# Attention values by token with the probabilities stationary, the shift ahead of them, and maxima taken over TensorE

## The chip, the core and the metric

One core of a Trainium2 chip runs the kernel: TensorE (PE) with its weight loads (PEld), VectorE (DVE), ScalarE (ACT), GpSimd (POOL) and the queue that issues DMAs (SP). The metric is the device time of one launch in microseconds, lower is better.

## The reference, cut to what matters

x is 16 sequences of 128 tokens with 128 features. Six layers follow, each added to x. The first, second and fourth are attentions of 16 heads, 8 columns each:

```python
x = x + _L0_attn_ref(_layernorm(x), ...)            # first: "genetic" scores, causal
x = x + _L0_xattn_ref(_layernorm(x), ctx, ctx, ...)  # second: cross attention, rope
x = x + _L0_ffn_ref(_layernorm(x), ...)              # hidden layer, fake-quantised
x = x + _L1_attn_ref(_layernorm(x), ...)             # fourth: causal attention
x = x + _L1_xattn_ref(ctx, _layernorm(x), mask, ...) # latent cross attention, 8 heads of 64
x = x + _L1_ffn_ref(_layernorm(x), ...)              # 6-bit block quantised linear layer
```

In each of the three attentions `attn = softmax(scores)`, `out = einsum('bhqk,bhkd->bhqd', attn, V)` and the result is projected by `Wo`. The hidden layer quantises by one scale for the whole activation, `sigmoid(clip) * max|x| / 127`, once for its input and once for its hidden activation, so it needs two maxima over everything.

## The kernel before, in words

The kernel is a raw program: each engine has its own instruction list, ordered by hand, and semaphores join them. It runs in stages: `prologue`, `first_attention`, `cross_attention`, `hidden_layer`, `causal_attention`, `latent_attention`. In an attention stage the loop counter u counts units; a unit is half the heads (8) of one sample, so a sample c takes two units, and each engine does, in unit u, pieces of several samples that lie apart in the pipeline (B = 16 samples, NU = 32 units).

Scores are made twice: in `pair` (L397) unit u+1's scores with queries on the partitions go into `sA`, and unit u's with keys on the partitions into `sB`. DVE takes row maxima of `sA` (`maxima`, L1287), splits them into two bf16 parts in `mm_hl`, PE turns them (last matmul of `pair`, into M[2]), ACT copies them to `mT_sb` (`shift_row`, L756), PE subtracts them from `sB` (`shift`, L430), and ACT takes the exponential into `probs` (`exps`, L762). On PE the order in a unit is: `pair` with the maxima turned; in an even unit `pv`, in an odd one the transposes of inputs; then `shift`; then, in an odd unit, the next sample's projections and last `project` of the sample before.

Values (`values`, L349): the value rows `vz`, padded with zeros to 32 columns per head, are the stationary operand, the probabilities (keys on partitions, 128 queries) are streamed, four heads of a group add into 32 partitions of `OB`, four groups side by side. Denominators (`dens`, L355) are made in the same way with `izero` (ones and zeros) in place of `vz`. The result stands by feature, 128 x 128, and so do the denominators. `quotient` (L1232) takes the reciprocal of 128 x 128 and multiplies; `oT` is what `project` (L445) loads. In the first attention, values run in odd units and denominators in even ones (L373, L387), and POOL masks the probabilities (L975). fp32 products are two matmul instructions each in the trace; all matmuls that go through the helper `put` have its line, L269.

In `hidden_layer` DVE reduces to one column per partition, POOL's `partition_all_reduce` (L1032, L1036) finds the maximum over the partitions, and DVE makes the scales (L1333, L1348).

## Time and profile before

| | |
|---|---|
| time, median of 3 runs | 939.49 us (938.42 to 939.61) |
| the profiled execution | 938.34 us, span 936.6 us |
| PE busy | 745.7 us (80%), weight loads 470.4 (50%) |
| DVE / ACT / POOL busy | 629.8 (67%) / 380.1 (41%) / 368.1 (39%) |
| chain that ended last | PE 59%, DVE 19%, issue 8%, POOL 8%, ACT 4% |
| granted PE clock, mean | 0.906 of full speed |

Busy time is what an engine's instructions cover; the rest of the span it waits. The chain is followed back from the last instruction to what released each step. The clock has two levels, 1.2 GHz (0.50) and 2.4 GHz (1.00). The stages lie about at 42 to 195 (first attention), 195 to 352 (cross), 352 to 396 (hidden layer), 396 to 572 (causal) and after that the latent attention with the last layer.

### The profile page before, as it was taken

The page shows a single profiled execution, that of the slowest core. Times are in us where ns is not written, and L with a number is a line of the kernel's source. Part 1 is how long each engine was busy: PE and PEld are TensorE (multiplying, and loading weights), DVE is VectorE, ACT ScalarE, POOL GpSimd, SP SyncE. Part 2 cuts the span into 40 slices and gives each one's busy share as a digit, 9 for nine tenths or more (in the row PEclk, how much of TensorE's full clock was granted, in tenths as well). Part 3 has the DMA queues.
Part 4 walks back from the last instruction along what each step waited for, and adds up shares of the span by engine and source line. Part 5 has one row for each costly group of instructions (what it writes and reads, how often), then busy time and mean ns, then how long its engine had stood idle before and what let it go on. Part 6 is the DMA issues. An engine that isn't in the chain of part 4 may idle for free.

```text
span 936.6 us, 20104 instructions
## 1 busy us (share of the span) xinstructions
PE 745.7 (80%) x7898; PEld 470.4 (50%) x7942; DVE 629.8 (67%) x1453; ACT 380.1 (41%) x724; POOL 368.1 (39%) x573
## 2 busy tenths in 40 slices
PE   4399999868888862348989886889989989998984
PEld 3145556445555541124545442566656656666663
DVE  5857999856888742547898763367676676776644
ACT  1256565313334322303333333455555554555520
POOL 6236666542444314275565321322322322332221
PEclk9999999878999975559999997899999999999965
DMA  8000000000000000000000000000000000000000
GB/s 258 0 1 3 2 2 2 2 1 2 2 1 3 1 1 0 0 1 2 2 2 2 2 2 0 1 2 4 4 5 4 7 4 4 5 4 5 5 3 9
DMA packets 8639, 8.36 MB, mean 9 GB/s; under 512 B 1185, under 2 KB 7265, under 8 KB 8546
## 3 DMA queue, kind: packets, MB, share of 16 engines
q1 hardware_dynamic: 8546, 7.08, 2.5%
q8 instruction: 64, 1.05, 0.5%
q14 instruction: 29, 0.24, 0.1%
HBM read 6.03 MB, written 1.05 MB: 8 GB/s over the span
## 4 chain that ended last, share of the span: by engine, by line
PE 59%; DVE 19%; issue 8%; POOL 8%; ACT 4%; DMA 0%; SPq 0%; POOLq 0%; DVEq 0%; ACTq 0%
PE sA L269 18%; PE M L269 15%; PE OB L269 13%; PE sB L269 10%; POOL zz L999 3%; ACT probs L768 3%; DVE lmx L1385 2%; DVE f L1132 1%; PE M L615 1%; DVE f6s L1130 1%; DVE big L1265 1%; DVE stats L1145 1%; POOL rs L941 1%; DVE rden L1234 1%; DVE lrow L1400 1%
## 5 line engine op out<-in xcount | busy, mean ns | idle before, releaser
L1290 DVE TENSOR_REDUCE mx<-sA 128x8 f32<-128x1024 f32 x64 | 78.4, 1225 | 44.4 <-PE sA L269 42.5
L269 PE MATMUL sA<-zz,qk 32*128 32x512 f32 x256 | 76.8, 673 | 22.6 <-ACT probs L768 17.7
L768 ACT ACTIVATE probs<-sB 128x1024 f32<-128x1024 f32 x64 | 65.6, 1024 | 65.8 <-PE sB L269 64.6
L1087 POOL TENSOR_TENSOR big<-big,lr 128x512 f32<-128x512 f32 x48 | 48.7, 1043 | 89.7 <-ACT lr L868 89.7
L937 POOL TENSOR_SCALAR rs<-mom 128x1 f32<-128x1 f32 (+1 forms) x100 | 19.4, 194 | 151.8 <-DVE mom L1146 144.1
L269 PE MATMUL sB<-zz,qk 32*128 32x512 f32 x256 | 75.4, 662 | 1.1 <-ACT probs L768 1.1
L999 POOL TENSOR_TENSOR zz<-qk,head_sb 128x512 f32<-128x512 f32 x64 | 65.3, 1042 | 17.4 <-ACT qk L825 16.1
L269 PE MATMUL M<-lwkv,xcT 128*128 128x512 f32 x128 | 70.5, 635 | 0.0
L1385 DVE TENSOR_REDUCE lmx<-sA 128x4 f32<-128x1024 f32 x32 | 39.2, 1225 | 40.8 <-PE sA L269 40.8
L760 ACT ACTIVATE mT_sb<-M 64x128 bf16<-64x128 f32 x64 | 17.4, 272 | 106.1 <-PE M L269 106.1
L941 POOL TENSOR_TENSOR rs<-rs,col_sb 128x1 f32<-128x1 f32 (+1 forms) x100 | 57.0, 570 | 8.3
L269 PE MATMUL OB<-probs,vz 128*32 128x128 f32 x1536 | 55.0, 287 | 4.9 <-DVE oT L1236 3.7
L269 PE MATMUL OB<-probs,izero 128*32 128x128 f32 x1536 | 54.3, 285 | 0.0
L1234 DVE RECIPROCAL rden<-OB 128x128 f32<-128x128 f32 x48 | 45.7, 951 | 12.0 <-PE OB L269 12.0
L1149 DVE TENSOR_SCALAR xn_all<-x_res,mom,rs 128x128 f32<-128x128 f32 x80 | 43.8, 570 | 12.6 <-POOL rs L941 12.6
L975 POOL TENSOR_SCALAR_AFFINE_SELECT probs<-probs 128x1024 f32<-128x1024 f32 x32 | 35.0, 1095 | 34.2 <-ACT probs L752 34.0
L752 ACT ACTIVATE probs<-big 128x1024 f32<-128x1024 f32 x32 | 33.7, 1055 | 34.9 <-DVE big L1265 34.9
L269 PEld LDWEIGHTS OB<-probs,vz 128*32 128x32 f32 x1536 | 42.5, 114 | 10.5 <-issue 5.0
L1265 DVE SCALAR_TENSOR_TENSOR big<-big,sB 128x1024 f32<-128x1024 f32 x32 | 38.9, 1216 | 12.4 <-PE sB L269 12.4
L269 PEld LDWEIGHTS OB<-probs,izero 128*32 128x32 f32 x1536 | 44.4, 115 | 3.8 <-issue 1.7
L269 PE MATMUL sA<-wide_sb,identb 128*128 128x512 bf16 x86 | 31.0, 403 | 18.1 <-POOL zz L999 12.0
L269 PEld LDWEIGHTS sA<-zz,qk 32*128 32x128 f32 x256 | 21.2, 194 | 41.6 <-issue 34.8
(276 smaller groups left out, 1846.2 us busy)
## 6 DMA issues: line engine op xcount, KB each, us to landing
x_res<-x_dram SPq DMA_DIRECT2D x4, 256.0 KB, 3.3
out_dram<-x_res SPq DMA_DIRECT2D x16, 64.0 KB, 1.5
wide_sb<-wide_in_dram SPq DMA_DIRECT2D x1, 640.0 KB, 4.9
lwkv<-l_wkv_dram SPq DMA_DIRECT2D x1, 512.0 KB
sqx_sb<-sq_x_dram SPq DMA_DIRECT2D x1, 384.0 KB, 5.3
rope_sb<-rope_in_dram SPq DMA_DIRECT2D x1, 320.0 KB, 6.4
sqd_sb<-sq_d_dram SPq DMA_DIRECT2D x1, 256.0 KB
lwq<-l_wq_dram SPq DMA_DIRECT2D x1, 256.0 KB
```

Of the source, the lines that this page charges most:

```text
L269: return nc.tensor.matmul(dst, lhsT, rhs_, start=start, stop=stop, skip_group_check=True)
L752: a(half_of(probs[c % 3], u), half_of(tt[c % 4], u), ACT.Exp, scale=0.25).then_inc(s_("a_P"), 1)
L768: a(half_of(probs[c % 3], u), sB[:, :].rearrange("p (h t) -> p h t", t=T), ACT.Exp, scale=SCALE)\
L941: p.tensor_tensor(dst[1], dst[0], half, ALU.pow).then_inc(s_(done), 1)
L975: p.affine_select(out=part, in_=part, compare_op=ALU.is_ge, fill=0.0, base=0, pattern=[[0, 8], [1, T]], channel_multiplier=-1).then_inc(s_ ...
L999: p.tensor_tensor(qkz[f % 2][:, i, :, :], repeated(qk[f % 2][:, i, :], GH), spanned(head_of, T), ALU.mult).then_inc(s_(ph + "_qkz"), 1)
L1087: p.tensor_tensor(qkn[n % 2][:, k, :].rearrange("p (h e) -> p h e", e=LD), qkr[n % 2][:, k, :].rearrange("p (h e) -> p h e", e=LD), spanne ...
L1149: return v.tensor_scalar(dst, src, mv, r, ALU.subtract, ALU.mult)
L1234: link(v.reciprocal(rden[:, :], OB[:, T:2 * T]))
L1265: v.scalar_tensor_tensor(w, w, 1.0, sB[:, :], ALU.add, ALU.mult).then_inc(s_("a_W"), 1)
L1290: v.tensor_reduce(mx[hf][:, :], sA[:, :].rearrange("p (h t) -> p h t", t=T), AX.X, ALU.max)\
L1385: v.tensor_reduce(lmx[w][:, :], sA[:, :].rearrange("p (m k) -> p m k", k=2 * T), AX.X, ALU.max)\
```

## The change

- **Values by token.** The probabilities of a head (128 keys x 128 queries, fp32) are now the stationary operand and `v9`, the value rows with a column of ones behind each head's 8, is streamed: 9 columns a head. `OB` holds, by token, 16 x 9 columns; the ninth is the denominator. `izero`, `vz` and `dens` go. The reciprocal is 128 x 16; `quotient` writes `otok` by token; PE transposes it (`turn_out`) and ACT copies it to `oT` (`out_rows`); then the projection as before. In the first attention, heads 0 to 7 run in the odd unit and 8 to 15 in the even one.
- **Order.** In cross and causal attention PE does `shift` right after `pair`, ahead of `pv`, and the maxima of unit u+1 are turned at the end of unit u (`turn_max`). ACT does the exponentials first in a unit and the turned maxima last. In the causal attention `project` stands ahead of the next sample's query, key and value products; in the cross attention between its query and key products and its value product.
- **Maxima.** Both of POOL's reductions are replaced by `whole_max`: PE transposes the column, DVE reduces 128 numbers on one partition, PE multiplies the result by a row of ones.

```diff
-            def values(ph, c):
-                for i in range(GH):
-                    for g in range(G):
-                        put(OB[rows32(g), 0:T], vz[c % 3][:, g, 32 * i:32 * i + 32], probs[c % 3][:, GH * g + i, :],
-                            start=i == 0, stop=i == GH - 1)
-
-            def dens(ph, c):
-                for i in range(GH):
-                    for g in range(G):
-                        last = put(OB[rows32(g), T:2 * T], izero[:, 32 * i:32 * i + 32], probs[c % 3][:, GH * g + i, :],
-                                   start=i == 0, stop=i == GH - 1)
-                last.then_inc(s_(ph + "_pv"), 1)
+            def values(c, unit):
+
+                for h in range(8 * unit, 8 * unit + 8):
+                    last = put(OV[:, h, :], probs[c % 3][:, h, :], v9[c % 3][:, h, :])
+                return last
+
+            def turn_out(ph, c, free, n):
+                pe_until.wait_ge(ph + "_oq", c + 1)
+                pe_until.wait_ge(ph + "_oT", c)
+                pe_until.wait_ge(free, n)
+                transpose(OT, otok[c % 2][:, :], ident[:, :]).then_inc(s_(ph + "_oc"), 1)
 
...
-                            dens("a", (u - 4) // 2)
+                            values((u - 4) // 2, 1).then_inc(s_("a_pv"), 1)
...
+                            turn_out("a", c, "a_abT", min((u + 9) // 2, B))
...
-                if on_t:
-                    hf = u % 2
-                    pe_until.wait_ge(ph + "_mm", u + 1)
-                    if u == 0:
-                        pe_until.wait_ge(*before[2])
-                    put(M[2][rows64(hf), 0:T], mm_hl[:, rows64(hf)], identb[:, :]).then_inc(s_(ph + "_mT"), 1)
+
+            def turn_max(ph, u, before):
+
+                pe_until.wait_ge(ph + "_mm", u + 1)
+                if u == 0:
+                    pe_until.wait_ge(*before)
+                put(M[2][rows64(u % 2), 0:T], mm_hl[:, rows64(u % 2)], identb[:, :]).then_inc(s_(ph + "_mT"), 1)
 
...
-                values(ph, c)
-                dens(ph, c)
+                values(c, 0)
+                values(c, 1).then_inc(s_(ph + "_pv"), 1)
 
             def project(ph, c, w):
                 pe_until.wait_ge(ph + "_oT", c + 1)
-                put(OB[:, 2 * T:3 * T], oT[c % 2][:, :], SQ[w]).then_inc(s_(ph + "_wo"), 1)
+                pe_until.wait_ge(ph + "_x", c)
+                put(OW, oT[c % 2][:, :], SQ[w]).then_inc(s_(ph + "_wo"), 1)
 
                 for u in range(-5, NU + 4):
-                    pair("x", u, False, (("a_T", NU), ("a_W", NU), ("a_x", B)))
+                    pair("x", u, False, (("a_T", NU), ("a_W", NU)))
+                    if 0 <= u < NU:
+                        shift("x", u)
                     if u % 2 == 0:
                         c = (u - 2) // 2
                         if 0 <= c < B:
                             if c == 0:
-                                pe_until.wait_ge("a_oT", B)
+                                pe_until.wait_ge("a_oq", B)
                             pv("x", c)
                     else:
                         f = (u + 5) // 2
                         if 0 <= f < B:
                             if f == 0:
-                                pe_until.wait_ge("a_abT", B)
+                                pe_until.wait_ge("a_oT", B)
                             pe_until.wait_ge("a_xn", f + 1)
                             pe_until.wait_ge("x_vz", f - 1)
                             pe_until.wait_ge("x_xcT", f)
                             transpose(M[0][:, 0:T], xn_all[:, f, :], ident[:, :])
                             transpose(M[0][:, T:2 * T], ctx[:, f, :], ident[:, :]).then_inc(s_("x_T"), 1)
-                    if 0 <= u < NU:
-                        shift("x", u)
-                    if u % 2:
+                        c = (u - 3) // 2
+                        if 0 <= c < B:
+                            turn_out("x", c, "x_vz", min((u + 3) // 2, B))
                         f = (u + 3) // 2
                         if 0 <= f < B:
                             pe_until.wait_ge("x_xcT", f + 1)
...
                             last.then_inc(s_("x_qk"), 1)
+                        c = (u - 3) // 2
+                        if 0 <= c < B:
+                            project("x", c, "x0_o")
+                        if 0 <= f < B:
                             pe_until.wait_ge("x_xcT", min(f + 2, B))
+                            pe_until.wait_ge("x_oT", (u - 3) // 2 + 1)
                             put(M[0][:, 2 * T:3 * T], xcT[f % 2][:, 1, :], SQ["x0_v"]).then_inc(s_("x_v"), 1)
-                        c = (u - 3) // 2
-                        if 0 <= c < B:
-                            project("x", c, "x0_o")
+                    if 0 <= u + 1 < NU:
+                        turn_max("x", u + 1, ("a_x", B))
+
+            def whole_max(bank, col, ready, row, top, done):
+                pe_until.wait_ge(ready, 1)
+                transpose(bank[0:1, 0:128], col, ident[:, :]).then_inc(s_(row), 1)
+                pe_until.wait_ge(top, 1)
+                put(bank[:, 128:129], ones[0:1, :], top_sb[:, :]).then_inc(s_(done), 1)
 
...
-                    pair("d", u, True, (("b_h", G * CH), ("b_h", G * CH), ("b_h", G * CH)))
+                    pair("d", u, True, (("b_h", G * CH), ("b_h", G * CH)))
+                    if 0 <= u < NU:
+                        shift("d", u)
...
+                        c = (u - 3) // 2
+                        if 0 <= c < B:
+                            turn_out("d", c, "d_vz", min((u + 3) // 2, B))
+                            project("d", c, "a1_o")
...
+            def out_rows(ph, c):
+                act_until.wait_ge(ph + "_oc", c + 1)
+                act_until.wait_ge(ph + "_wo", c - 1)
+                a(oT[c % 2][:, :], OT, ACT.Copy).then_inc(s_(ph + "_oT"), 1)
...
             def cross_attention():
-                for u in range(-5, NU):
+                for u in range(-5, NU + 4):
                     if 0 <= u < NU:
-                        shift_row("x", u)
-                    f = (u + 5) // 2
+                        exps("x", u, "a_pv")
+                    c, f = (u - 3) // 2, (u + 5) // 2
+                    if u % 2 and 0 <= c < B:
+                        act_until.wait_ge("x_oc", c + 1)
                     if u % 2 and 0 <= f < B:
                         act_until.wait_ge("x_T", f + 1)
                         act_until.wait_ge("x_v", f - 1)
                         a(xcT[f % 2][:, :, :], M[0][:, 0:2 * T].rearrange("p (i t) -> p i t", i=2), ACT.Copy)\
                             .then_inc(s_("x_xcT"), 1)
-                    if 0 <= u < NU:
-                        exps("x", u, "a_pv")
+                    if u % 2 and 0 <= c < B:
+                        out_rows("x", c)
                     f = (u + 3) // 2
                     if u % 2 and 0 <= f < B:
                         value_rows("x", f, M[0][:, 2 * T:3 * T], "a_pv")
+                    if 0 <= u + 1 < NU:
+                        shift_row("x", u + 1)
 
...
                 dve_until.wait_ge(ph + "_pv", c + 1)
-                link(v.reciprocal(rden[:, :], OB[:, T:2 * T]))
-                dve_until.wait_ge(ph + "_wo", c - 1)
-                v.tensor_tensor(oT[c % 2][:, :], OB[:, 0:T], rden[:, :], ALU.mult).then_inc(s_(ph + "_oT"), 1)
+                link(v.reciprocal(rden[:, :], OV[:, :, HD]))
+                dve_until.wait_ge(ph + "_oc", c - 1)
+                v.tensor_tensor(by_head(otok[c % 2][:, :]), OV[:, :, 0:HD], spanned(rden[:, :], HD), ALU.mult)\
+                 .then_inc(s_(ph + "_oq"), 1)
 
...
+            def whole_max(bank, row, top, done):
+
+                dve_until.wait_ge(row, 1)
+                v.tensor_reduce(top_sb[:, :], bank[0:1, 0:128], AX.X, ALU.max).then_inc(s_(top), 1)
+                dve_until.wait_ge(done, 1)
```

Not shown: the causal attention on ACT is changed as the cross attention is; `v9` is set to ones at the start in place of the zeros of `vz`; the waits on `OB` and `M[0]` follow the new readers; `OV`, `OW`, `OT` name the parts of the banks that hold the values by token, the projection and the turned values.

## Rows read from the trace of the kernel before

**Rows 1.** Stage table: stretch, its us, busy us (instructions) of each engine, PEclk.
```profile
100.00:150.00 50.00, 48.43 (x783) 30.25 (x791) 45.54 (x86) 30.86 (x45) 33.36 (x44) 1.00 0.01 2
220.00:300.00 80.00, 67.90 (x1051) 44.21 (x1051) 65.55 (x134) 32.27 (x59) 31.79 (x46) 1.00 0.01 2
430.00:540.00 110.00, 100.37 (x1402) 56.68 (x1410) 94.08 (x194) 39.88 (x84) 61.79 (x104) 1.00 0.01 2
```

**Rows 2.** Timeline, first attention, PE: start us, us, what [idle before <-releaser].
```profile
130.60 0.49 PE L269 MATMUL M<-sqa_sb,oT 128*128 128x128 f32 x2
...
133.35 1.08 PE L269 MATMUL OB<-probs,izero 128*32 128x128 f32 x32
...
134.36 0.49 PE L269 MATMUL M<-sqa_sb,xnT 128*128 128x128 f32 x2
...
138.66 0.49 PE L269 MATMUL M<-sqa_sb,oT 128*128 128x128 f32 x2
```

**Rows 3.** Timeline, cross attention, PE, one sample from turned maxima to turned maxima.
```profile
250.90 0.24 PE L269 MATMUL M<-identb,mm_hl 128*64 128x128 bf16 x1
...
251.07 1.08 PE L269 MATMUL OB<-probs,vz 128*32 128x128 f32 x32
...
252.96 0.40 PE L269 MATMUL sB<-mT_sb,wide_sb 32*128 32x128 bf16 x8
...
254.56 0.66 PE L269 MATMUL sA<-zz,qk 32*128 32x512 f32 x1 [1.21 <-ACT probs L768]
...
259.17 0.24 PE L269 MATMUL M<-identb,mm_hl 128*64 128x128 bf16 x1
```

**Rows 4.** Timeline, causal attention, PE and weight loads, one sample.
```profile
476.01 0.24 PE L269 MATMUL M<-identb,mm_hl 128*64 128x128 bf16 x1
...
479.03 0.11 PEld L269 LDWEIGHTS sA<-wide_sb,identb 128*128 128x128 bf16 x2 [0.74 <-POOL zz L999]
...
479.58 0.11 PEld L269 LDWEIGHTS sB<-wide_sb,identb 128*128 128x128 bf16 x2 [0.44 <-ACT probs L768]
...
485.22 0.24 PE L269 MATMUL M<-identb,mm_hl 128*64 128x128 bf16 x1
```

**Rows 5.** Latent values on the timeline, then load groups (busy us, mean ns of one).
```profile
765.03 1.90 PE L269 MATMUL OB<-xnT,probs 128*128 128x65 f32 x16
766.76 1.08 PE L269 MATMUL M<-lwkv,xcT 128*128 128x512 f32 x2
...
L269 PEld LDWEIGHTS OB<-probs,izero 128*32 128x32 f32 x1536 | 44.4, 115 | 3.8 <-issue 1.7
L269 PEld LDWEIGHTS OB<-ghat,probs 128*128 128x128 f32 x256 | 31.0, 198 | 1.2 <-issue 1.2
L597 PEld LDWEIGHTS M<-ident,big 128*128 128x128 f32 x192 | 21.6, 147 | 16.1 <-issue 12.1 <-ACT xnT L851 3.4 <-POOL big L1087 0.5
```

**Rows 6.** Timeline, hidden layer and behind it: scales made, POOL's next step.
```profile
357.33 0.21 DVE L1333 TENSOR_SCALAR sc<-sc 128x1 f32<-128x1 f32 x1 [5.20 <-POOL sc L1032]
...
364.10 1.03 POOL L1024 TENSOR_TENSOR lrow<-xn_all,sc 128x512 f32<-128x512 f32 x1 [6.81 <-issue]
...
387.38 0.21 DVE L1348 TENSOR_SCALAR sc<-sc 128x1 f32<-128x1 f32 x1 [0.55 <-POOL sc L1036]
...
394.87 0.82 POOL L1051 TENSOR_TENSOR lrow<-big,sc 128x384 f32<-128x384 f32 x1 [6.80 <-issue]
```

**Rows 7.** Groups by line and form: busy us, mean ns of one.
```profile
L1234 DVE RECIPROCAL rden<-OB 128x128 f32<-128x128 f32 x48 | 45.7, 951 | 12.0 <-PE OB L269 12.0
L1398 DVE RECIPROCAL lden<-OB 128x4 f32<-128x4 f32 x32 | 5.7, 179 | 24.5 <-PE OB L269 24.5
L776 ACT ACTIVATE vz<-M 128x128 f32<-128x128 f32 x32 | 8.8, 276 | 9.5 <-PE M L269 9.5
```

**Rows 8.** Timeline around a fall of the clock, then stage table of two stretches.
```profile
317.10 0.24 PE L269 MATMUL M<-identb,mm_hl 128*64 128x128 bf16 x1
...
326.96 0.24 PE L269 MATMUL M<-identb,mm_hl 128*64 128x128 bf16 x1
...
322.90:326.20 3.30, 3.30 (x16) 2.99 (x20) 1.77 (x6) 1.28 (x2) 0.58 (x1) 0.50 0.00 0
916.80:918.30 1.50, 1.50 (x9) 1.50 (x7) 1.33 (x6) 0.00 (x0) 0.00 (x0) 0.50 0.00 0
```

78 lines of the change are left out of this document (43 added, 35 removed).

## The prediction, made blind

> **What bounds the kernel now.** I read the stage table first, for who is busy in each stage, then one sample's timeline in each of the three attention stages, then the priced groups, then the windows in which TensorE's clock fell. In the first attention TensorE (PE) is busy 48.4 of 50 us and its timeline has no gap that another engine ends; the work is limited by PE alone [rows 1]. A sample takes 138.66 - 130.60 = 8.06 us [rows 2]. In the cross attention PE is busy 67.9 of 80 us [rows 1]; a sample takes 259.17 - 250.90 = 8.27 us, and once in it PE stands 1.21 us for the exponentials [rows 3]. In the causal attention it is busy 100.4 of 110 us [rows 1]; a sample takes 485.22 - 476.01 = 9.21 us, and in it PE's weight loads stand 0.74 us for POOL's masked copies and 0.44 us for the exponentials [rows 4]. VectorE (DVE), at 45.5 of 50, 65.6 of 80 and 94.1 of 110 us, has slack in each [rows 1]. So what is added to PE in these 48 samples is added to the end, and what is taken from DVE is worth nothing by itself. Between the cross and the causal attention no matmul can run while GpSimd (POOL) finds the maximum of a column: 5.20 us until the scale can be made, then 6.81 us before POOL's first quantising step, and later 0.55 and 6.80 us [rows 6].
>
> **The change part by part.**
>
> *Values.* Before, a sample has 16 value and 16 denominator products, each two matmul instructions with 32 columns loaded and 128 streamed, four of them side by side. The denominators take 134.36 - 133.35 = 1.01 us [rows 2]; in the cross attention both together take 252.96 - 251.07 = 1.89 us, from their first matmul to the shift's [rows 3]. After, there are 16 products of two instructions, each loading a full 128-column fp32 stationary (the probabilities) and streaming 9 columns. No row of before streams 9. The nearest is the latent attention's value product: a full fp32 load and 65 columns, 16 instructions from 765.03 to 766.76, so 1.73/16 = 0.108 us each [rows 5]. Is that interval the load or the stream? A load of 32 columns lasts 0.115 us and one of 128 columns 0.198, so 96 columns more cost 0.083, and 128 cost 0.083 x 128/96 = 0.111 us, latency left out [rows 5]: it is the load, and fewer columns streamed don't shorten it. 32 x 0.108 = 3.46 us a sample. The lower bound comes from a transpose's load, 0.147 us, that is 0.051 less than 0.198 [rows 5]: about half, once the latency is off, and at half the price the values would take 1.73 us. I take 3.46, because form, type and instructions per product are those of the changed code. The added work is 3.46 - 1.89 = 1.57 us in cross and causal, 3.46 - 2 x 1.01 = 1.44 us in the first attention.
>
> *Quotient, transpose, copy.* The reciprocal shrinks from 128 elements (0.951 us) to 16; the 4-element one costs 0.179, so I take 0.19 and DVE gains 0.76 us a sample [rows 7]. In its place comes a PE transpose (its load of 0.147 us overlaps, 0.11 in the flow [rows 5]) and a ScalarE (ACT) copy of 128x128, 0.276 us as for the value rows [rows 7]. At each stage's end the chain loses 0.76 and gains about 0.11 + 0.28 and two hand-overs of near 0.1 each: nothing.
>
> *Order, first attention.* Only the values, half per unit, and the transpose count: 1.44 + 0.11 = 1.55 us. The projection now waits for ACT's copy, which stands behind the exponentials; DVE's gain brings these forward by as much, so I take 0 (bounds 0 to 0.5). 16 x 1.55 = 24.8 us.
>
> *Order, cross.* The shift goes ahead of the values, so in the even unit the exponentials (1.02 us) run behind 3.46 us of values instead of in the open: the 1.21 us of [rows 3] go. In the odd unit ACT's exponentials start right after the shift and the input copy and the new output copy stand behind them; the query and key products don't need either (their inputs were copied a sample earlier), but the projection behind them does, and behind it on PE the value product and the turned maxima. In pieces, from the timeline: even unit 1.07 scores, 0.22 shift, 3.46 values, 0.17 maxima turned = 4.92. Odd unit 1.07 scores; then from the shift's start 0.44 to the exponentials, 0.93 in them, 0.38 input copy, 0.28 output copy, 0.05 = 2.08 until the projection, of which PE fills 1.44 (shift, three transposes, 0.89 of products); projection, value product and maxima 0.59 = 3.74. Sum 8.66 against 8.27: +0.39, 16 times 6.2 us.
>
> *Order, causal.* Here the wait is worse: the projection now stands ahead of the next sample's query, key and value products and waits for exponentials, input copy and output copy of ACT in turn. Queued behind it on PE are those products, and behind them POOL's masked copies, which have over 3 us to spare under the values. Even unit: masks and scores 2.03, shift 0.22, values 3.46, maxima 0.15 = 5.86. Odd: 2.03, then 0.44 + 0.93 + 0.55 + 0.05 = 1.97 until the projection, 0.22 for it, 0.66 for the products, 0.15 = 5.03. Sum 10.89 against 9.21 [rows 4]: +1.68, 16 times 26.9 us. The maxima, some 1.75 us after the scores, are early in both.
>
> *Maxima over TensorE.* Each now takes a transpose, a DVE reduction of 128 numbers on one partition and a broadcast product: 0.5 + 0.3 + 0.5 by the 0.49 us of an fp32 pair [rows 2], with hand-overs about 1.6 us (bounds 1.2 to 2.5, the clock being low there). The first gives 5.20 - 1.6 = 3.6 us and, as POOL no longer ran a custom reduction, the 6.81 us less the step's start, about 6.0; the second costs 1.6 - 0.55 = 1.0 and gives 6.8 [rows 6]. Sum -15.4 us. If the 6.8 us pauses stay, only -2.6.
>
> *Low clock as it is now.* Five of the 48 samples' values already run at 1.2 GHz at the stages' ends; there the added 1.57 doubles: about +7 us.
>
> *Sum with the clock as before*: 24.8 + 6.2 + 26.9 - 15.4 + 7 = +49.5 us.
>
> *The clock.* This is the largest term. The granted clock fell during the cross attention from 322.9 to 326.2, mean 0.50 (1.2 GHz), though PE was busy for all of it and had stood for no more than the usual 1.21 us before; from the turned maxima at 317.10 to those at 326.96 the sample took 9.86 in place of 8.27 us, +1.59 [rows 8]. And from 916.8 to 918.3 it was 0.50 in the middle of the latent values, with weight loads back to back (1.50 of 1.50 us) [rows 8]. So weight loads that fill PE's time do not keep the clock at 2.4 GHz. The new values are 3.46 us a sample in which loads fill PE and the matmuls beside them are shorter than in either row. The Trainium skill (TensorE: Matmul & The Clock Gate, Part 1) has the gate follow how busy the PE has recently been; by loads counted as busy the clock would stay, by these rows it would not. I expect a fall after nearly every sample's values in cross and causal, where they are one block, and now and then in the first attention, where they are halved. Priced by the +1.59 of one fall: cross two falls' worth a sample (the values themselves may run at the low clock, and then last 6.9 us), causal one, first attention half of one: 16 x (2 + 1 + 0.5) x 1.59 = +89 us. Bounds: none, 0, and twice as many, +178.
>
> **The rivals.**
> 1. *Clock falls* (the forecast): +49.5 + 89 = +138.5. Chance 0.55.
> 2. *Clock stays as it is*: +49.5, so 988. For it: one fall in the 80 us and more of steady cross attention is rare. Against it: both falls of [rows 8]. Chance 0.30.
> 3. *Loads at half the price*, the side of a gain. If the stationary probabilities load at a transpose's pace, the values take 1.73 us: 1.73 less than priced for 48 samples is 83 us, so with the clock up 49.5 - 83 = -33.5, and the 7 us of the low clock gone too, -40.5: 898. It needs a load under 0.08 us; the row of 0.108 with 65 columns speaks against it [rows 5]. Chance 0.05.
> 4. *The change doesn't do what it says*: POOL's 6.8 us pauses belong to the next stage's first instructions and stay: +12.8 on either of the first two. Chance 0.05, near 1001 or 1090.
> 5. *More falls than priced*, PE mostly at 1.2 GHz in all three stages: above +178 for the clock, beyond 938.3 + 49.5 + 178 = 1166. Chance 0.05.
>
> **How the numbers follow.** The profiled execution took 938.34 us, its span 936.6 and 1.74 around it; the median of the runs is 939.49, so the two agree to 0.1% and I add to 938.34. The likeliest is 938.3 + 138.5 = 1077 us. The range reaches down to rival 2 less 13 for its pieces (975) and up to twice the falls with a stall of 0.5 us in the first attention (1175); about 0.10 lies below and 0.08 above. A measurement of this kernel tells about 0.2% from no change. Faster 0.06 (rival 3 and an unseen gain), same 0.01, slower 0.93.
>
> **What would show it.** Values: 32 loads in some 3.5 us at the high clock. If 1.7, rival 3. Hidden layer: no 5 us and no 6.8 us of idle POOL. Causal: PE waiting over 1 us for ACT ahead of the projection, cross 0.6 us. Clock: under 0.85 on average in cross and causal for the forecast, near 1.00 for rival 2. The prediction is wrong if the clock stays at 1.00 in the steady part of all three stages, or if the loads of a 9-column product take less than 0.1 us.

## The result, and the profile after

The changed kernel takes 1051.38 us (median of 3 runs, 1043.27 to 1057.67) against 939.49: the ratio is 1.119, 95% interval 1.106 to 1.131. The profiled execution took 1051.38 us, its span 1049.6; the mean granted clock is 0.839 where it was 0.906. Slower was forecast, with 1077 us, and 1051 lies within 975 to 1175; the range and the sign held. Single terms of the sum missed in both directions, and the largest, the clock's, was too large.

The page of the changed kernel: busy times, the clock in 40 slices, then the groups of the new values and the new quotient.

```profile
PE 897.8 (86%) x6426; PEld 628.7 (60%) x6460; DVE 578.1 (55%) x1453; ACT 383.3 (37%) x772; POOL 365.2 (35%) x571
...
PEclk9999999657778785657877899669999999999975
...
L276 PEld LDWEIGHTS OB<-v,probs 128*128 128x128 f32 x1536 | 206.9, 219 | 8.8 <-issue 3.8
...
L276 PE MATMUL sA<-zz,qk 32*128 32x512 f32 x256 | 93.8, 813 | 3.3 <-POOL zz L1043 3.3
...
L1271 DVE RECIPROCAL rden<-OB 128x16 f32<-128x16 f32 x48 | 12.3, 255 | 92.3 <-PE OB L276 92.3
```

The loads of the values weigh 206.9 us. VectorE is relieved (578 in place of 630 us), and the kernel is slower all the same. The clock row dips from the end of the first attention to the end of the causal one. Even the score products, which the change doesn't touch, grew: 813 ns a piece, and 674 in the kernel with 112 columns below, whose clock is up. The stage table of the changed kernel (columns as in [rows 1]), steady stretches of the three attentions:

```profile
100.00:170.00 70.00, 69.63 (x726) 50.26 (x727) 48.04 (x102) 38.02 (x60) 40.11 (x52) 1.00 0.01 2
...
490.00:640.00 150.00, 137.91 (x976) 90.64 (x988) 70.81 (x191) 38.85 (x93) 56.27 (x96) 0.82 0.00 1
...
260.00:380.00 120.00, 120.00 (x933) 97.36 (x928) 67.41 (x157) 36.37 (x78) 41.43 (x59) 0.79 0.01 1
```

PE is busy for all 120 us of cross attention, and the clock is 0.79 all the same. One sample there, on the timeline of PE, answers to [rows 3]:

```profile
263.91 0.24 PE L276 MATMUL M<-identb,mm_hl 128*64 128x128 bf16 x1
...
265.09 0.65 PE L276 MATMUL sB<-mT_sb,wide_sb 32*128 32x128 bf16 x8
...
266.37 1.92 PE L276 MATMUL M<-xcT,sqx_sb 128*128 128x128 f32 x8
...
269.93 0.40 PE L276 MATMUL sB<-mT_sb,wide_sb 32*128 32x128 bf16 x8
270.25 3.74 PE L276 MATMUL OB<-v,probs 128*128 128x9 f32 x32
273.92 0.24 PE L276 MATMUL M<-identb,mm_hl 128*64 128x128 bf16 x1
```

From turned maxima to turned maxima it takes 273.92 - 263.91 = 10.01 us, before 8.27. The 32 loads last 273.92 - 270.25 = 3.67 us, 0.115 each, at the high clock. What is slow comes right behind a block of values: the shift at 265.09 takes 0.65 us and 0.40 at 269.93, the query and key products 1.92 us (in the kernel with the values undone 1.06). The stage table of the block and of the stretch behind the one before:

```profile
270.25:273.92 3.67, 3.67 (x37) 3.65 (x33) 1.85 (x3) 1.02 (x1) 2.44 (x4) 1.00 0.00 0
265.00:268.30 3.30, 3.30 (x25) 3.01 (x20) 1.74 (x4) 1.47 (x3) 0.00 (x0) 0.50 0.01 2
```

The granted clock is 1.00 in the block and 0.50 (1.2 GHz) from 265.0 to 268.3, with loads busy in 3.01 of 3.30 us there. So in this sample the block of values runs at the high clock and the work behind it pays. Not every sample is like it. From one projection to the next, ten of fifteen cross samples take 8.75 to 10.07 us at a mean clock of 0.83 to 0.89; three take 12.0 to 12.8 us (0.63 to 0.67), and their block of values, 4.9 to 5.4 us long, runs at the low level in part; the last two are at 0.50 throughout and take 14.38 and 9.80. In the causal attention two samples of fifteen stay at 1.00, twelve lie between 0.74 and 0.87 and the last is at 0.50. The projection there waits for ScalarE's copy:

```profile
562.05 0.80 PE L276 MATMUL OB<-sqd_sb,oT 128*128 128x128 f32 x2 [0.59 <-ACT oT L755]
...
567.08 3.74 PE L276 MATMUL OB<-v,probs 128*128 128x9 f32 x32
...
575.61 0.80 PE L276 MATMUL OB<-sqd_sb,oT 128*128 128x128 f32 x2 [0.59 <-ACT oT L755]
```

This sample takes 13.56 us, before 9.21 [rows 4].

The first attention behaves otherwise. From 85 to 188 us all its samples are at 1.00 and the steady ones take 9.42 us; the fall comes once, at its end, and lasts into the cross attention. Projections on the timeline, then the stage table:

```profile
122.59 0.47 PE L276 MATMUL M<-sqa_sb,oT 128*128 128x128 f32 x2
...
132.01 0.47 PE L276 MATMUL M<-sqa_sb,oT 128*128 128x128 f32 x2
...
180.00:190.00 10.00, 9.52 (x93) 6.62 (x89) 6.93 (x17) 3.46 (x5) 4.73 (x9) 1.00 0.01 2
190.00:200.00 10.00, 10.00 (x42) 8.19 (x41) 4.91 (x10) 2.44 (x4) 4.02 (x5) 0.50 0.00 0
```

The hidden layer, where the first maximum is found, and GpSimd's first step behind it (timeline), answers to [rows 6]:

```profile
421.30 0.28 DVE L1369 TENSOR_REDUCE top_sb<-M 1x1 f32<-1x128 f32 x1 [0.47 <-PE M L507]
...
422.26 0.22 DVE L1377 TENSOR_SCALAR sc<-M,sc 128x1 f32<-128x1 f32 x1 [0.68 <-PE M L276]
...
423.02 1.04 POOL L1068 TENSOR_TENSOR lrow<-xn_all,sc 128x512 f32<-128x512 f32 x1 [3.09 <-DVE gscale L1379]
```

From the reduced column (begun at 420.67, done 0.17 us later) to the scale it is 1.42 us in place of 5.20, and GpSimd starts 0.1 us behind the scales, without its 6.81 us pause.

Cut at four marks that every kernel has (the first transposed `ctx`; the column of maxima reduced; GpSimd's first step on the hidden activation; the first and the last small reciprocal of the latent attention), eight of the profiled executions compare so, in us (the causal column ends at the first small reciprocal, so it holds the start of the latent attention too):

| kernel | to cross | cross | hidden | causal | latent | clock | median us |
|---|---|---|---|---|---|---|---|
| before | 195.9 | 156.0 | 42.9 | 211.1 | 313.3 | 0.906 | 939.49 |
| after | 225.7 | 194.9 | 26.9 | 271.6 | 313.1 | 0.839 | 1051.38 |
| maxima alone | 195.0 | 159.1 | 27.0 | 210.1 | 313.3 | 0.913 | 922.82 |
| values undone | 195.0 | 131.1 | 27.1 | 207.0 | 310.2 | 0.925 | 889.50 |
| order undone | 225.5 | 238.9 | 27.0 | 281.7 | 310.3 | 0.809 | 1103.92 |
| 112 columns | 212.6 | 163.8 | 26.6 | 246.0 | 309.5 | 0.941 | 977.44 |
| 65 columns | 220.4 | 165.1 | 26.7 | 247.9 | 314.7 | 0.899 | 994.58 |
| values halved | 225.5 | 227.0 | 26.7 | 269.8 | 311.0 | 0.818 | 1079.05 |

The table says where the 113 us went: +29.8, +38.9, -16.0, +60.5 and -0.2. Each row is one execution, and stages with the same code differ between rows: the latent one from 309.5 to 314.8 over all the kernels run, the stretch up to the cross attention from 212.6 to 215.8 in three kernels with 112 columns. Differences of 3 to 5 us in one column say little.

### The profile page after: what moved, and what is told of

The parts are those of the page before. It is cut to its first block and busy times, and to the rows that moved or that the text cites. A ratio compares the mean times of both kernels' runs of the same rounds, so it can differ in the third digit from the quotient of the medians.

```text
span 1049.6 us, 17330 instructions
## 1 busy us (share of the span) xinstructions
PE 897.8 (86%) x6426; PEld 628.7 (60%) x6460; DVE 578.1 (55%) x1453; ACT 383.3 (37%) x772; POOL 365.2 (35%) x571
## 5 line engine op out<-in xcount | busy, mean ns | idle before, releaser
L276 PEld LDWEIGHTS OB<-v,probs 128*128 128x128 f32 x1536 | 206.9, 219 | 8.8 <-issue 3.8
L276 PE MATMUL OB<-v,probs 128*128 128x9 f32 x1536 | 210.2, 277 | 0.9 <-DVE x_res L1280 0.9
L276 PE MATMUL sA<-zz,qk 32*128 32x512 f32 x256 | 93.8, 813 | 3.3 <-POOL zz L1043 3.3
L276 PE MATMUL sB<-zz,qk 32*128 32x512 f32 x256 | 93.8, 813 | 0.0
L1043 POOL TENSOR_TENSOR zz<-qk,head_sb 128x512 f32<-128x512 f32 x64 | 65.2, 1039 | 25.7 <-ACT qk L867 24.4
L1271 DVE RECIPROCAL rden<-OB 128x16 f32<-128x16 f32 x48 | 12.3, 255 | 92.3 <-PE OB L276 92.3
L276 PEld LDWEIGHTS sB<-mT_sb,wide_sb 32*128 32x128 bf16 x512 | 26.2, 114 | 50.4 <-issue 44.7
L762 ACT ACTIVATE big<-sA 128x1024 f32<-128x1024 f32 x32 | 32.8, 1024 | 46.7 <-PE sA L276 46.7
L1303 DVE SCALAR_TENSOR_TENSOR big<-big,sB 128x1024 f32<-128x1024 f32 x32 | 38.9, 1216 | 18.8 <-PE sB L276 18.8
L1055 POOL TENSOR_TENSOR qk<-gz 128x256 f32<-128x256 f32 x16 | 11.6, 724 | 102.5 <-DVE gz L1363 102.5
L1019 POOL TENSOR_SCALAR_AFFINE_SELECT probs<-probs 128x1024 f32<-128x1024 f32 x32 | 34.9, 1092 | 26.6 <-ACT probs L785 26.5
L276 PE MATMUL sA<-lrow,probs 64*128 64x256 f32 x256 | 41.9, 452 | 0.0
L1188 DVE TENSOR_SCALAR xn_all<-x_res,mom,rs 128x128 f32<-128x128 f32 x80 | 34.9, 459 | 12.4 <-POOL rs L985 12.4
```

Source lines behind the costliest of these rows:

```text
L276: return nc.tensor.matmul(dst, lhsT, rhs_, start=start, stop=stop, skip_group_check=True)
L762: a(half_of(tt[ua // 2 % 4], ua), sA[:, :].rearrange("p (h t) -> p h t", t=T), ACT.Tanh)\
L1019: p.affine_select(out=part, in_=part, compare_op=ALU.is_ge, fill=0.0, base=0, pattern=[[0, 8], [1, T]], channel_multiplier=-1).then_inc(s_ ...
L1043: p.tensor_tensor(qkz[f % 2][:, i, :, :], repeated(qk[f % 2][:, i, :], GH), spanned(head_of, T), ALU.mult).then_inc(s_(ph + "_qkz"), 1)
L1188: return v.tensor_scalar(dst, src, mv, r, ALU.subtract, ALU.mult)
L1303: v.scalar_tensor_tensor(w, w, 1.0, sB[:, :], ALU.add, ALU.mult).then_inc(s_("a_W"), 1)
```

## The experiments

### The three parts of the change, one at a time

**The maxima alone.** The kernel before with `whole_max` in place of both reductions of GpSimd:

```diff
-                p.partition_all_reduce(sc[:, 5:6], sc[:, 4:5], 128, bass.bass_isa.ReduceOp.max).then_inc(s_("b_gmax"), 1)
...
+                transpose(bank[0:1, 0:128], col, ident[:, :]).then_inc(s_(row), 1)
...
+                v.tensor_reduce(top_sb[:, :], bank[0:1, 0:128], AX.X, ALU.max).then_inc(s_(top), 1)
...
+                put(bank[:, 128:129], ones[0:1, :], top_sb[:, :]).then_inc(s_(done), 1)
```

> The kernel before with the maxima over TensorE alone; values and order stay as they were. The profile of the changed kernel has the stretch from the reduced column of maxima to GpSimd's first step behind it 16.0 us shorter (42.9 to 26.8). If that is the worth of this part by itself: 939.5 - 16.0 = 923.5 us, range 919 to 928, with the granted clock as before, 0.906. Rival: part of the 16 us comes back in the causal attention, because GpSimd's 6.8 us pause covered work that others did meanwhile: 930 to 936 us.

Measured 922.82 us, ratio 0.982 (0.980 to 0.984), clock 0.913. The hidden stretch went from 42.9 to 27.0 us, and the whole gain, 16.7 us, arrived (the other stages moved by 3.1 us or less): the rival falls.

**Values undone.** The changed kernel with `values`, `dens` and `quotient` of before:

```diff
-                values(c, 0)
-                values(c, 1).then_inc(s_(ph + "_pv"), 1)
+                values(ph, c)
+                dens(ph, c)
```

> The changed kernel with the values and denominators as they were (value rows and ones stationary in 32 columns, probabilities streamed, quotient by feature, no turning back); the new order and the new maxima stay. Theory A, the new values cause both the added work and the lower clock: mean granted clock back at 0.90 or more, the causal and cross stages at least as short as before, and the 1.21 us wait for the exponentials in the cross attention gone, at most 16 x 1.2 = 19 us: 905 to 924 us. Theory B, the new order of shift, maxima and projection lowers the clock: clock at 0.87 or less and 950 to 1000 us.

Measured 889.50 us (889.09 to 890.93), ratio 0.947 (0.946 to 0.949), clock 0.925. It is theory A: the clock is back as soon as the old values are, with the new order in place. The time is 15.5 us below the forecast span; I had credited the order with the waits alone. The steady cross attention on the timeline of this kernel, from one block of turned maxima to that of the next sample:

```profile
239.78 0.24 PE L276 MATMUL M<-identb,mm_hl 128*64 128x128 bf16 x1 [0.30 <-DVE mm_hl L1314]
...
241.52 1.06 PE L276 MATMUL M<-xcT,sqx_sb 128*128 128x128 f32 x8
...
246.84 0.24 PE L276 MATMUL M<-identb,mm_hl 128*64 128x128 bf16 x1 [0.30 <-DVE mm_hl L1314]
```

7.06 us a sample, and before 8.27: as much less as the 1.21 us for which the scores had waited [rows 3]. In part that is chance, for now VectorE's maxima are late, by 0.30 us. PE's idle time a sample went from 1.25 to 0.31 us (67.90 of 80 us busy in [rows 1], now 57.39 of 60 from 250 to 310), and its busy time fell by 0.27. Over the stage the order gives 159.1 - 131.1 = 28.0 us, more than the 16 x 1.21 = 19.4. The rest goes along with the clock: in the kernel with the maxima alone four cross samples of 8.27 us take 8.80 to 9.53 at 0.86 to 0.93, and the last two stand at 0.68 and 0.70; with the new order every cross sample from 221 us on is at 1.00. In the causal attention the order gives only 3.1 us.

**Order undone.** The changed kernel with the maxima turned at the end of `pair` and the shift behind the values, as before:

```diff
+                if on_t:
+                    turn_max(ph, u, ("b_h", G * CH) if causal else ("a_x", B))
...
-                    if 0 <= u < NU:
-                        shift("x", u)
...
-                    if 0 <= u + 1 < NU:
-                        turn_max("x", u + 1, ("a_x", B))
```

> The changed kernel with the old order of turned maxima and shift in cross and causal attention (the projection stays where the change put it); the new values and maxima stay. Theory A, values cause the low clock: mean clock 0.82 to 0.86, the waits for the exponentials come back in the open, about 1.2 us a sample in the cross and 1 us in the causal attention: 1051 + 35 = 1060 to 1090 us. Theory B, the order causes it: clock at 0.89 or more, 970 to 1010 us.

Measured 1103.92 us, ratio 1.177 (1.172 to 1.182), clock 0.809: theory A in kind, 14 us beyond its span and below its clock. The same order cost 922.8 - 889.5 = 33.3 us with the old values and 52.5 with the new ones. The wait is back unchanged (timeline, a score product of the cross attention, beside the stage table's row of that stage):

```profile
305.85 1.19 PE L276 MATMUL sA<-zz,qk 32*128 32x512 f32 x1 [1.21 <-ACT probs L807]
```

```profile
260.00:430.00 170.00, 155.49 (x1008) 113.28 (x1001) 73.60 (x174) 40.81 (x84) 45.66 (x65) 0.67 0.00 1
```

but the clock is 0.67 in place of 0.79, and the product behind the wait lasts 1.19 us where it lasted 0.66 in [rows 3]. Whether that is where the other 19 us are is asked again below.

### Does the clock follow the streamed columns?

**112 columns in place of 9.** Same loads, same count, same order; only the streamed operand is wider. What a product writes beyond its own nine columns, the next head's product writes over.

```diff
-                    last = put(OV[:, h, :], probs[c % 3][:, h, :], v9[c % 3][:, h, :])
+                    last = put(OB[:, 9 * h:9 * h + 112], probs[c % 3][:, h, :], v9[c % 3][:, 9 * h:9 * h + 112])
```

> The changed kernel with 112 columns streamed through each head's stationary probabilities in place of 9; the 103 columns behind a head's own are garbage that the next head's product writes over. The weight loads are the same 1536. Theory A1, TensorE's time in the values is set by the loads and the clock falls because little is streamed beside them: the 32 products of a sample still take 3.5 to 3.8 us at the high clock, the clock in cross and causal attention rises from 0.8 to 0.95 or more, and the time falls to 938 - 16 + 27 + 6 + 27 = some 980 to 1000 us. Theory A2, loads count like any other work and the clock falls for another reason: clock as before, 1045 to 1060 us. Theory A3, the columns add to the loads: 32 x 103 columns more, a block of 5 us and more, over 1090 us.

Measured 977.44 us (975.93 to 979.52), ratio 1.041 (1.039 to 1.043), clock 0.941: theory A1, 3 us below its span, and 74 us less than the changed kernel for more than ten times the streamed columns. The stage table of this kernel:

```profile
228.00:360.00 132.00, 128.61 (x1173) 100.06 (x1166) 81.65 (x198) 46.83 (x100) 49.16 (x70) 0.98 0.01 1
450.00:600.00 150.00, 134.59 (x1134) 93.17 (x1148) 83.11 (x213) 44.81 (x107) 62.68 (x106) 1.00 0.00 1
```

And its timeline, a sample of the cross and one of the causal attention:

```profile
282.94 0.24 PE L276 MATMUL M<-identb,mm_hl 128*64 128x128 bf16 x1
...
286.04 0.49 PE L276 MATMUL OB<-sqx_sb,oT 128*128 128x128 f32 x2 [0.19 <-ACT oT L755]
...
288.15 3.83 PE L276 MATMUL OB<-v,probs 128*128 128x112 f32 x32
291.90 0.24 PE L276 MATMUL M<-identb,mm_hl 128*64 128x128 bf16 x1
...
502.81 0.24 PE L276 MATMUL M<-identb,mm_hl 128*64 128x128 bf16 x1
...
506.77 0.49 PE L276 MATMUL OB<-sqd_sb,oT 128*128 128x128 f32 x2 [0.95 <-ACT oT L755]
...
510.30 3.83 PE L276 MATMUL OB<-v,probs 128*128 128x112 f32 x32
514.05 0.24 PE L276 MATMUL M<-identb,mm_hl 128*64 128x128 bf16 x1
```

A block of values takes 291.90 - 288.15 = 3.75 us, 0.117 a load, against 3.67 with 9 columns. So here the loads set the time of the block, and 103 columns more on each cost 0.08 us in all. This kernel shows the change with its clock up: 8.96 us a sample in the cross attention, 11.24 in the causal one, with 0.19 and 0.95 us of waiting for ScalarE's copy.

The Trainium skill (TensorE: Matmul & The Clock Gate, LDWEIGHTS) prices a load by its columns alone, columns / 1.2 in ns; for 128 columns that is an estimate of 107 ns. The 115 to 117 measured here, with whatever is streamed beside them, stand near it. The same page (Part 1) has the clock set by how busy the engine has recently been. By PE's busy row that reading fails in this case: 120.00 of 120 us busy at 0.79 with 9 columns, 128.61 of 132 at 0.98 with 112. The measurement decides.

**65 columns**, the count of the latent values [rows 5]; the same edit with another number.

> The changed kernel with 65 columns streamed a head in place of 9, as many as the latent attention's value products, whose stage is at 0.99 of the clock; the columns behind a head's own are written over. With 112 columns it took 977.4 us at a clock of 0.941. If the loads alone set the time of the block, it is 3.5 to 3.8 us as with 112. Theory A, streamed columns hold the clock up in proportion: half way, 1000 to 1030 us, clock 0.88 to 0.92. Theory B, a point between 9 and 112 decides, and the latent stage shows that 65 lie beyond it: 975 to 990 us. Theory C, 112 are barely enough: 1040 to 1051 us.

Measured 994.58 us (990.26 to 996.02), clock 0.899. The median lies between the spans, 5 us below A's and 5 above B's, and the mean clock is in A's span. By stage it is theory B: from 249 to 373 us and from 459 to 614 us every cross and causal sample is at 1.00 and takes 8.92 and at most 11.20 us, as short as with 112 columns. What remains is the end of the first attention, at 0.50 from 194 to 220 us where 112 columns stay at 1.00: the stretch up to the cross attention took 7.8 us more. The 5.2 us more in the latent attention, whose code is the same, are within what executions differ by. With 9, 65 and 112 columns on the same loads the time is 1051, 995 and 977 us.

**Less streamed in the kernel before.** Three of four heads' products in a group take 32 of the 128 queries, and the ones are ones everywhere:

```diff
+                    n = T if i == 0 else 32
...
-                        put(OB[rows32(g), 0:T], vz[c % 3][:, g, 32 * i:32 * i + 32], probs[c % 3][:, GH * g + i, :],
+                        put(OB[rows32(g), 0:n], vz[c % 3][:, g, 32 * i:32 * i + 32], probs[c % 3][:, GH * g + i, 0:n],
...
-                link(v.memset(izero[:, :], 0.0))
+                link(v.memset(izero[:, :], 1.0))
```

> The kernel before, with part of the work left out: in each group of four heads the products of the last three, values and denominators, stream 32 of the 128 queries, and the ones are ones in all 32 columns. Every weight load stays; 48 of the 64 instructions of values and 48 of the 64 of denominators stream a quarter. Nothing else is touched, no order, no wait. If loads alone set the pace of those products (1.89 us for 128 instructions of four groups side by side) their time stays. Theory A, few streamed columns beside loads let the clock fall: clock from 0.906 to 0.80 to 0.88 and, with less work, more time, 955 to 1010 us. Theory B, it falls only with full loads of 128 columns as in the changed kernel: clock 0.90 to 0.92, 925 to 940 us.

The counts in that text are wrong: a sample has 32 instructions of values and 32 of denominators, 64 in all. Measured 914.14 us, ratio 0.977 (0.973 to 0.980), clock 0.901. Neither theory: their premise fell, since the products got shorter, both kinds together from 254.59 to 255.59 us, 1.00 in place of 1.89. So the old values were bound by what they stream, and the 64 loads of 32 columns need at most 1.00 us. As less time was spent in those loads, the run says little on the clock. It says something else: in the first attention the sample still took 136.84 - 128.79 = 8.05 us, with waits in place of work (timeline of PE; the last two rows are from the cross attention, the first of the values and the shift behind the denominators):

```profile
128.79 0.49 PE L269 MATMUL M<-sqa_sb,oT 128*128 128x128 f32 x2
130.24 0.66 PE L269 MATMUL sA<-zz,abT 32*128 32x512 f32 x1 [0.53 <-DVE big L1267]
133.40 0.39 PE L269 MATMUL sA<-wide_sb,identb 128*128 128x512 bf16 x1 [0.36 <-POOL zz L984]
136.84 0.49 PE L269 MATMUL M<-sqa_sb,oT 128*128 128x128 f32 x2
...
254.59 0.61 PE L269 MATMUL OB<-probs,vz 128*32 128x128 f32 x32
...
255.59 0.40 PE L269 MATMUL sB<-mT_sb,wide_sb 32*128 32x128 bf16 x8
```

PE was not the only limit there: with nearly 1 us less of PE's work a sample VectorE and GpSimd hold it at the same 8.06 us [rows 2].

### The length of the block

**Values in halves** in the cross and the causal attention too, each half behind a shift:

```diff
-                    if u % 2 == 0:
-                        c = (u - 2) // 2
+                    c = (u - 1) // 2 if u % 2 else (u - 2) // 2
...
-                            pv("x", c)
+                        pv("x", c, 1 - u % 2)
```

> The changed kernel with the values of a sample in two halves in cross and causal attention too: heads 0 to 7 right behind the shift of the odd unit, 8 to 15 right behind the shift of the even one. Same instructions, same 3.7 us of values a sample. In both theories ScalarE's copies, for which the projection waited 0.59 us (causal), now run under a half of the values. Theory A, the length of one unbroken block of loads with little streamed decides on the clock; the first attention, which has half blocks, shows 1.00 from 100 to 170 us: clock over 0.92 in all, 955 to 980 us. Theory B, the share of such work in a sample decides: clock 0.83 to 0.87 as in the changed kernel, 1025 to 1050 us.

Measured 1079.05 us (1078.31 to 1085.08), ratio 1.152, clock 0.818. Theory A falls: in these two stages shorter blocks don't hold the clock. Theory B said low and was missed as well, the time by 29 us and the clock, forecast as 0.83 or more. The cross attention lost 32 us, with nearly every sample at 12.79 us and 0.63, as now one half runs at the low level itself; the causal one changed little (269.8 against 271.6). The timeline of PE:

```profile
303.11 1.95 PE L276 MATMUL OB<-v,probs 128*128 128x9 f32 x16
...
306.93 3.58 PE L276 MATMUL OB<-v,probs 128*128 128x9 f32 x16
```

**Halves with 112 columns.** The same edit on the kernel with 112 columns.

> The kernel with 112 columns streamed a head (977.4 us, steady clock 0.98 to 1.00) with the sample's values in two halves, each behind a shift, as in the run that had 9 columns and went from 1051 to 1079 us with them. Theory A, halving by itself saves the waits for ScalarE ahead of the projection (0.95 us a sample in the causal, 0.19 in the cross attention) and the loss of that run was the clock alone (0.62 in its cross attention): 977.4 - 16 x 1.14 = 959 us, range 954 to 966. Theory B, halving costs something of its own, a wait for VectorE or the banks: 977 us or more at the same clock.

Measured 969.71 us (964.43 to 970.64), clock 0.942: 7.7 us faster than one block, where with 9 columns the same edit made the kernel 28 us slower. So the loss was the clock, as A says. The median lies between the two spans and the gain is less than half of A's 18: the projection of the causal attention still waits 0.54 us for the copy, and the stretch up to the cross attention, where nothing was changed, took 3 us more in the profiled execution.

**Order undone with 112 columns.**

> The kernel with 112 columns streamed a head and the old order of turned maxima and shift, as in the run that had 9 columns and took 1103.9 us, 52.5 more than the changed kernel. With the old values the same order cost 922.8 - 889.5 = 33.3 us. Theory A, the order has its price (the 1.21 us wait for the exponentials and what goes with it, 33 us) and the 19 us on top of it were the clock, 0.67 in the cross attention of that run: clock 0.92 or more, 977.4 + 33 = 1010 us, range 1003 to 1016. Theory B, with the long block of values the old order costs more by itself: clock the same and 1025 to 1032 us.

Measured 1003.64 us (998.16 to 1007.65), 26.2 more than 977.4, clock 0.98 in the steady cross attention. Theory A: with the clock up the old order costs no more than with the old values (33.3), so by this difference half of the 52.5 us was the clock (26.2 against 52.5).

### A cheaper load

**bf16 probabilities and value rows.** Both are rounded to bf16, and a product is one instruction.

```diff
+        pb = [t[:, :, :].rearrange("p h t -> p (h t)")[:, 0:H * T // 2].bitcast(bf16)
+              .rearrange("p (h t) -> p h t", t=T) for t in probs]
-        v9 = many(3, "v9", [128, H, HD + 1])
+        v9 = many(3, "v9", [128, H, HD + 1], bf16)
```

> The changed kernel with probabilities and value rows in bf16 (rounded), so that each of the 16 products of a sample is one instruction with a bf16 load; order, maxima, transpose and copy stay. Theory A, an instruction's load sets the price and a bf16 load of 128 x 128 is no cheaper than one of the two fp32 loads: the block is half, 16 x 0.117 = 1.9 us. Theory B, it is cheaper (the 95 ns load of the masks in bf16 against 192 for an fp32 one): 1.0 us or less. In both the block is at most half as long as the fp32 one. If the clock follows what is streamed beside loads, it still falls now and then, since 9 columns are streamed per load: 890 to 930 us at a clock of 0.88 to 0.92; if the shorter block keeps it up, 860 to 890 us, at or below the 889.5 us of the kernel with the old values.

Measured 930.93 us (923.3 to 931.58), ratio 0.991, clock 0.870. The block is 0.56 us for 16 loads, so theory B on the price: less than a third of an fp32 load. The mean clock is a little below the first case of the text, and the time that PE gained turned into waits (timeline of PE, a sample of the first attention, then a block of values and the wait behind it in the cross attention):

```profile
131.97 0.49 PE L278 MATMUL M<-sqa_sb,oT 128*128 128x128 f32 x2 [1.23 <-ACT oT L757]
...
137.91 0.33 PE L369 MATMUL M<-ident,otok 128*128 128x128 f32 x1 [1.07 <-DVE otok L1275]
...
141.00 0.65 PE L278 MATMUL M<-sqa_sb,oT 128*128 128x128 f32 x2 [1.23 <-ACT oT L757]
...
261.51 0.56 PE L278 MATMUL OB<-v,probs 128*128 128x9 bf16 x16
...
263.16 0.24 PE L278 MATMUL M<-identb,mm_hl 128*64 128x128 bf16 x1 [1.09 <-DVE mm_hl L1338]
```

The mean hides two opposite things. In the cross attention, where the fp32 block brought the clock down, every sample from 246 to 328 us is at 1.00 and takes 6.86 us. In the first attention, where the fp32 halves had left it at 1.00, most samples now have 0.71 to 0.83 and take 10.6 to 10.8 us; PE is busy there for only 54.60 of 70 us. So low clock also came where PE waits more and loads less. The run doesn't separate waits from narrow streams there, and the streamed columns aren't shown to be the only thing that moved the clock in this kernel.

The turning back of the values is a chain of its own (quotient, transpose, copy, projection): even the samples of the first attention at 1.00 take 141.00 - 131.97 = 9.03 us, where the old values take 8.06. Even at a third of the load this form of values is 41 us slower than the old one with the same order and maxima.

### The better kernel

Values undone is faster than both kernels. In its causal attention the query, key and value products waited 0.67 us for ScalarE's input copy behind the exponentials (timeline of PE):

```profile
441.92 0.71 PE L276 MATMUL M<-xcT,sqd_sb 128*128 128x128 f32 x4 [0.67 <-ACT xcT L837]
```

So the transpose of that input goes one unit earlier, and its copy with it:

```diff
+                        f = (u + 6) // 2
+                        if 0 <= f < B:
...
+                            transpose(M[0][:, 0:T], xn_all[:, f, :], ident[:, :]).then_inc(s_("d_T"), 1)
                     else:
```

> The kernel with the old values, the new order and the new maxima (889.5 us), and in the causal attention the transpose of the next input one unit earlier, behind the values of the even unit, with its ScalarE copy moved along. There the products of query, key and value waited 0.67 us a sample for that copy, which stood behind the exponentials. If nothing else is late: 889.5 - 16 x 0.67 = 879 us, range 877 to 882. Rival: the copy now stands ahead of the shift's row on ScalarE, or VectorE, busy 75 of 100 us there, is late next: 884 to 890 us.

Measured 885.15 us (881.62 to 885.74), ratio 0.941 (0.939 to 0.944): the fastest of all, 5.9% below the kernel before. The gain is 4.4 us, not 10.7; it is the rival, VectorE is next. The timeline of PE:

```profile
430.95 0.24 PE L276 MATMUL M<-identb,mm_hl 128*64 128x128 bf16 x1 [0.30 <-DVE mm_hl L1314]
...
435.88 0.24 PE L276 MATMUL M<-identb,mm_hl 128*64 128x128 bf16 x1 [0.28 <-DVE mm_hl L1314]
...
439.90 0.24 PE L276 MATMUL M<-identb,mm_hl 128*64 128x128 bf16 x1 [0.30 <-DVE mm_hl L1314]
```

## Why the prediction came out as it did

The kernel with 112 columns separates the sum into two parts. "Clock up" is that kernel less the one before, by stage; "clock" is the changed kernel less that one. The 112 columns make a block 0.08 us longer than 9 do, so up to 48 x 0.08 = 4 us of the first part belong to the second. The two parts aren't clean: the kernel before has low stretches of its own at the stage ends, which the kernel with 112 columns mostly lacks, and the differences above between executions (the latent -3.8 among them) stand in every line.

| term | predicted | measured |
|---|---|---|
| first attention, clock up | +24.8 | +16.7 |
| cross, clock up | +6.2 | +7.8 |
| maxima | -15.4 | -15.9 alone, -16.3 here |
| causal, clock up | +26.9 | +34.9 |
| low clock at the stage ends | +7 | not apart; latent -3.8 |
| clock, first / cross / causal | 12.7 / 50.9 / 25.4 | 13.1 / 31.1 / 25.6 |
| clock, elsewhere | 0 | 3.9 |

*The price of a load held.* 0.108 us from the latent values' row [rows 5], 0.115 measured. Rival 3, a load at half the price, is out. The length of a sample at the high clock was forecast as 8.66 us (cross) and 10.89 (causal) and measured as 8.96 and 11.24; of the 0.30 and 0.35 missing, (0.117 - 0.108) x 32 = 0.29 is that load. The cross attention's odd unit took 286.86 - 283.12 = 3.74 us as forecast, with pieces that missed by up to 0.2 us against each other.

*The order held, its waits were over-priced.* The 1.21 us wait for the exponentials is gone. The waits that took their place were forecast as 0.64 (cross) and over 1 us (causal), and were 0.19 and 0.95 with the clock up, 0 (cross) and 0.59 (causal) in the samples shown of the changed kernel, where PE itself is slower and comes later. In the cross attention PE's own work ahead of the projection, priced at 1.44 us, took (286.04 - 0.19) - 284.09 = 1.76 with the clock up, so less of the chain was left to wait for.

*The first attention was over-priced.* +1.55 us a sample predicted; the steady period is 132.01 - 122.59 = 9.42 us, so +1.36. PE's work grew as priced: over eight samples its busy time is 62.36 us before (98.36 to 162.84) and 74.89 after (94.35 to 169.66), 1.57 more a sample. But "the work is limited by PE alone" was wrong. Before, PE stood idle for 0.27 us a sample, and that shrank to 0.05; VectorE and GpSimd set nearly the same period, as the run with fewer streamed columns showed. Over the stage with the clock up it is 16.7/16 = 1.04; one reason that the traces show is that the kernel before ends this stage at a mean clock of 0.70 (178.71 to 195.93 us), where the one with 112 columns stays at 1.00.

*The maxima held* within 1 us, in each of their pieces, so rival 4 (the pauses stay) fell.

*The clock: right in kind for two stages, wrong in its pieces.* In the cross and the causal attention the loads that fill PE with 9 columns streamed beside them don't hold the clock, as read from [rows 8], and rival 2 (clock stays, 988 us) fell; rival 5's +178 is far from the 74 us that the clock cost. The step that failed is "cross two falls' worth a sample": 3.18 us forecast, 31.1/16 = 1.94 measured. I had let the values themselves run at the low clock and last 6.9 us. Most blocks lasted 3.74 us in the trace, as at 270.25: in most samples the fall comes behind them. That is 20 of the 26 us between 1077 and 1051. The price of a fall was off as well. A cross sample with one fall takes 9.8 to 10.0 us against 8.96, so about 1.0 and not 1.59; the 1.94 is a mean of such samples, three of 12.0 to 12.8 and the low stretch at the stage's end. The causal term was one fall's worth and came out at 1.60 a sample, again as a mean, of samples from 9.8 to 14.3 us.

*Luck.* The first attention's clock term, 12.7 forecast and 13.1 measured, agrees by chance. The forecast was half a fall a sample; no sample had one up to 188 us, and all but 0.4 us of the difference arose behind that. The clock row on the page of the kernel with 112 columns (a slice is 24.4 us) stands at 9 in its first nine slices, to 219.6 us, and that of the changed kernel above (26.2 us) falls to 6 in the eighth:

```profile
PEclk9999999997999997759999999789999999999986
```

*Open.* That the halves make the falls worse in the cross attention is seen in the trace and not explained, nor why the first attention, with the same halves, kept its clock up to 188 us. Putting the causal projection behind the products wasn't tried: those products write the bank that ScalarE reads for the copy at that time.

## What to carry to other kernels

Before making a large fp32 tile stationary for a few streamed columns, price the loads from a row of that form and then the clock behind them: here values by token cost 88 us with the clock up (977.4 - 889.5; loads, turning back and waits for its copy together) and the clock 74 more. Undo the parts of a mixed change one at a time: two of these three are worth 50 us together, and the third hid them. Putting the shift ahead of the values paid 28.0 us in the cross attention and 3.1 in the causal one, where other waits came next (0.67 us for the input copy, then VectorE's maxima); look for the next wait before pricing one that goes.

## What the hardware showed unexpectedly

- More work took less time: 112 streamed columns a load in place of 9, with the same loads, 1051.4 to 977.4 us.
- An engine that the profile shows as busy for 120.00 of 120 us was granted 0.79 of its clock; in most samples the level fell behind the block of loads, not in it.
- With bf16 loads the clock came back to 1.00 in the cross attention and left it in the first attention, where PE had come to wait (54.60 of 70 us busy).
- Sixteen bf16 loads of 128 x 128 took 0.56 us, 0.035 each; the 32 fp32 loads of the same tiles 3.67 us, 0.115 each.
- 64 loads of 32 columns for four groups side by side fit into 1.00 us, though one is recorded with 0.115 us [rows 5]: they overlap. By the price of the Trainium skill (TensorE: Matmul & The Clock Gate, LDWEIGHTS), 32 / 1.2 = 27 ns each, an estimate for them one behind the other is 1.7 us; the measured time decides.
- Work given to PE and VectorE in GpSimd's place removed not only GpSimd's reduction but a pause of 6.8 us behind it, twice.
